# Attention with the values stationary in four column strips, fp32 unsplit, inside a three-stage decoder layer

## The chip, the cores and the metric

One Trainium2 chip, one core. The metric is the device time of one execution of the whole program in microseconds (us); less is better.

## What is computed

A pre-norm decoder layer on x of shape (16, 256, 512): causal self-attention with rotary positions (16 heads of 32), then a long-convolution mixing with a context, then a mixture of two experts of eight. All of it is fp32. The change touches the attention only:

```python
qkv = x @ Wqkv.T + bqkv                      # x is layer-normed
q, k = _rope(q), _rope(k)
att = jnp.einsum('bhqd,bhkd->bhqk', q, k) * scale
att = jax.nn.softmax(jnp.where(causal, att, -jnp.inf), axis=-1)
y = jnp.einsum('bhqk,bhkd->bhqd', att, v)
y = y.transpose(0, 2, 1, 3).reshape(b, t, c) @ Wo.T + bo
```

## The kernel before

It runs attention, convolution and experts one after the other. The attention (function `attention`, lines 114 to 677) is written by hand on raw engines with semaphores. Precision comes from splitting: an operand is kept as a rounded high part and the remainder (type fp32r), and a product is the sum hi·hi, hi·lo, lo·hi.

**Pipeline over batches.** `schedule` (L103) calls `body(b0, b1, b2, b3)` for n = 0 to 17, and on each engine one body serves four batches at different stages: b0 = n + 1 is loaded and normed, b1 = n is projected to q, k, v, b2 = n - 1 goes through scores, softmax and values, b3 = n - 2 through the output projection. A body has twelve steps s = 0 to 11. In step s the batch b2 has unit u = s. A group g of four heads has three units: u = 3g takes queries 0 to 127 of all four heads against 128 keys, 3g+1 and 3g+2 take queries 128 to 255 of two heads each against 256 keys (`unit`, L183).

**A step on TensorE** (`body`, L663): scores of unit s into `s_bank`; `turn_probs` of unit s-1 (four transposes, L565); `general`, the step's piece of other work; `values` of unit s-2. `general` (L610) is x transposes of b1 in steps 0 and 1 (L593), the v projection in 2 and 9, the q and k projections in 3, 5, 7, 8 (24 matmuls each), y transposes of b3 in 4 and 6 (L652), the output projection in 10 and 11 (12 matmuls each). A step with a projection is called heavy here, one without light: light are 0, 1, 4 and 6.

**The other engines** follow the same steps, each in its own program order. VectorE (DVE) takes maxima of the scores (L444), ScalarE (ACT) the exponentials with row sums (L334). The turned probabilities are split by `p_high` on ACT (L342) and `p_low` on DVE (L452). `values` (L568) has the probabilities as stationary operand, 128x128, and the split v (`v_split`) as moving operand: per block 64 columns with p_hi and 32 columns with p_lo, so y comes out with queries on partitions. `cross` (ACT, L348) and `combine` (DVE, L459, L463) add the parts, `scale_y` (GpSimd, POOL, L283) multiplies by the inverse row sums into `y_rows`; y is then turned (L652), and ACT and DVE make `yT_hi` (L381) and `yT_lo` (L503) with the bias of v.

**Rotary and the stack.** After a q or k projection (`AFTER_QK`), ACT copies it out (L373), DVE multiplies by sine (L495), POOL by cosine and adds (L300, L302); at `ROTATED` ACT and DVE split it (`r_hi` L360, `r_lo` L481). Then SyncE (SP) issues three DMAs (L240) that stack it into `q_stack` or `k_stack`. Pieces i = 0, 1 (q and k of groups 0, 1) are waited for by the scores of unit 0, pieces i = 2, 3 by those of unit 6 (L548 to L550). SP's queue in a body: load of the residual `x_res` (L226), load of x (L230, waits for the x transposes), the four stacks, the two stores of `x_mid` (L244).

Of the kernel before, what the change touches and what calls it, by code (L numbers as in the profile page):

```python
# [28 lines left out]
P = 128  # L29
# [84 lines left out]
def attention(nc, x, Wqkv, bqkv, Wo, bo, cos_t, sin_t, ssm_kernel, ssm_D, x_mid, taps_d):  # L114
# [3 lines left out]
    with ExitStack() as ctx:  # L118
# [8 lines left out]
        y_rows, x_res = w_stage[:, 0:NT, :], w_stage[:, NT:2 * NT, :]  # L127
# [17 lines left out]
        v_split = [sb(f"v_split{i}", [P, NT, NHEAD, 2, HD], F32R) for i in range(2)]  # L145
# [4 lines left out]
        p_hi, p_lo = sb("p_hi", [P, 2, 512], F32R), sb("p_lo", [P, 2, 512], F32R)  # L150
        y_cross, y_sum = sb("y_cross", [P, NT, GH, HD]), sb("y_sum", [P, NT, GH, HD])
# [21 lines left out]
        v_done, v_hi_done, v_lo_done = sem("v_done"), sem("v_hi_done"), sem("v_lo_done")  # L173
        yt_done, yt_hi_done, yt_lo_done = sem("yt_done"), sem("yt_hi_done"), sem("yt_lo_done")
# [3 lines left out]
        pt_done, p_hi_done, p_lo_done, pv_done = sem("pt_done"), sem("p_hi_done"), sem("p_lo_done"), sem("pv_done")  # L178
        cross_out, inv_done, ysum_done, y_done = sem("cross_out"), sem("inv_done"), sem("ysum_done"), sem("y_done")
# [20 lines left out]
        AFTER_QK = (4, 6, 8, 9)  # L200
        ROTATED = (6, 8, 10, 11)
# [5 lines left out]
        def _(sp):  # L207
# [13 lines left out]

            def body(b0, b1, b2, b3):
# [8 lines left out]
                if b1:  # L231
                    ge(sp, scores_done, b1.n * 12 - 12)
                    for i in range(4):
                        stack, low, high = (q_stack, 64, (0, 32)) if i % 2 == 0 else (k_stack, 32, (0, 64))
                        g0 = 2 * (i // 2)
                        sp.wait_ge(r_hi_done, b1.n * 4 + (i + 1))
                        sp.wait_ge(r_lo_done, b1.n * 4 + (i + 1))
                        for at, src in ((high[0], r_hi), (high[1], r_hi), (low, r_lo)):
                            dst = stack[b1.parity][at:at + HD].rearrange("d (r g) t -> d r g t", r=GH)[:, :, g0:g0 + 2, :]
                            sp.dma_start(dst.bitcast(F32), src[:, i % 2, :].bitcast(F32)).then_inc(stacked[b1.parity][i], 16)  # L240
# [9 lines left out]
        def _(pool):  # L250
# [23 lines left out]
            pool.tensor_tensor(taps_lo[:, 0:C], taps_backwards, taps_hi[:, 0:C].bitcast(F32), ALU.subtract).then_inc(taps_built, 1)  # L274
            pool.wait_ge(const_loaded, 16 * CONST_LOADS)

            def scale_y(b, g):
                pool.wait_ge(ysum_done, b.n * 4 + (g + 1))
                if g == 0:
                    ge(pool, yt_done, b.n * 2)  # L280
                out = y_rows.rearrange("p t (h d) -> p t h d", d=HD)[:, :, 4 * g:4 * g + 4, :]
                inv = view(inv_sum[:], 4 * g, [[NHEAD, NT], [1, GH], [0, HD]])
                pool.tensor_tensor(out, y_sum[:], inv, ALU.mult).then_inc(y_done, 1)  # L283

            def body(b0, b1, b2, b3):
                for s in range(12):
# [4 lines left out]
                    if s == 2 and b3:  # L291
                        scale_y(b3, 3)
                    if s in (5, 8, 11) and b2:
                        scale_y(b2, (s - 5) // 3)
# [14 lines left out]
        def _(act):  # L309
# [29 lines left out]
            def p_high(b, u):  # L339
                act.wait_ge(pt_done, b.n * 12 + (u + 1))  # L340
                ge(act, pv_done, b.n * 12 + (u - 1))
                act.activation(p_hi[:, u % 2, :], t_bank[u % 2][:], ACT.Copy).then_inc(p_hi_done, 1)  # L342

            def cross(b, g):
                act.wait_ge(pv_done, b.n * 12 + (3 * g + 3))
                ge(act, ysum_done, b.n * 4 + g)
                src = y_bank[:].rearrange("p (t h w d) -> p t h w d", t=NT, h=GH, w=2)[:, :, :, 1, :]
                act.activation(y_cross[:], src, ACT.Copy).then_inc(cross_out, 1)  # L348

            def body(b0, b1, b2, b3):  # L350
                for s in range(12):
                    bank = g_bank[(s - 1) % 3]
                    if s in ROTATED and b1:
                        i = ROTATED.index(s)
                        act.wait_ge(rot_done, b1.n * 4 + (i + 1))
                        if i < 2:
                            ge(act, stacked[1 - b1.parity][i + 2], (b1.k + b1.parity) * 48)
                        else:
                            act.wait_ge(stacked[b1.parity][i - 2], b1.k * 48 + 48)
                        act.activation(r_hi[:, i % 2, :], q_rot[:, i % 2].rearrange("p m t -> p (m t)"),  # L360
                                       ACT.Copy).then_inc(r_hi_done, 1)
# [14 lines left out]
                    if s in (5, 7) and b3:  # L376
                        t = (s - 5) // 2
                        act.wait_ge(yt_done, b3.n * 2 + (t + 1))
                        ge(act, wo_done, b3.n * 2)
                        for k in range(KT):  # L380
                            ins = act.activation(yT_hi[:, k, t * P:(t + 1) * P], bank[:, k * P:(k + 1) * P],  # L381
                                                 ACT.Identity, bias=bias_v[:, k:k + 1])
                        ins.then_inc(yt_hi_done, 1)
                    if s in (3, 10) and b1:
                        t = (3, 10).index(s)
# [3 lines left out]
                        act.activation(v_split[b1.parity][:, t, :, 0, :], bank[:].rearrange("p (h d) -> p h d", d=HD),  # L389
                                       ACT.Copy).then_inc(v_hi_done, 1)  # L390
                    if s == 2 and b3:
                        cross(b3, 3)
                    if s in (5, 8, 11) and b2:
                        cross(b2, (s - 5) // 3)
                    if s == 0 and b3:
                        p_high(b3, 11)
                    if s >= 1 and b2:
                        p_high(b2, s - 1)
# [6 lines left out]
        def _(dve):  # L405
# [43 lines left out]
            def p_low(b, u):  # L449
                dve.wait_ge(p_hi_done, b.n * 12 + (u + 1))  # L450
                ge(dve, pv_done, b.n * 12 + (u - 1))
                dve.tensor_tensor(p_lo[:, u % 2, :], t_bank[u % 2][:], p_hi[:, u % 2, :].bitcast(F32),  # L452
                                  ALU.subtract).then_inc(p_lo_done, 1)

            def combine(b, g):
                if g == 0:
                    ge(dve, y_done, b.n * 4)
                dve.wait_ge(pv_done, b.n * 12 + (3 * g + 3))
                dve.reciprocal(inv_sum[:, :, 4 * g:4 * g + 4], row_sum[:, :, 4 * g:4 * g + 4]).then_inc(inv_done, 1)  # L459
                dve.wait_ge(cross_out, b.n * 4 + (g + 1))  # L460
                ge(dve, y_done, b.n * 4 + g)
                src = y_bank[:].rearrange("p (t h w d) -> p t h w d", t=NT, h=GH, w=2)[:, :, :, 0, :]
                dve.tensor_tensor(y_sum[:], src, y_cross[:], ALU.add).then_inc(ysum_done, 1)  # L463

            def body(b0, b1, b2, b3):
                for s in range(12):
                    if b2:
                        maxima(b2, s)
                    if s == 2 and b3:
                        combine(b3, 3)  # L470
                    if s in (5, 8, 11) and b2:
                        combine(b2, (s - 5) // 3)
                    if s == 0 and b3:
                        p_low(b3, 11)
                    if s >= 1 and b2:
                        p_low(b2, s - 1)
                    bank = g_bank[(s - 1) % 3]
                    if s in ROTATED and b1:
                        i = ROTATED.index(s)
                        dve.wait_ge(r_hi_done, b1.n * 4 + (i + 1))  # L480
                        dve.tensor_tensor(r_lo[:, i % 2, :], q_rot[:, i % 2].rearrange("p m t -> p (m t)"),  # L481
                                          r_hi[:, i % 2, :].bitcast(F32), ALU.subtract).then_inc(r_lo_done, 1)
# [15 lines left out]
                    if s in (5, 7) and b3:  # L498
                        t = (s - 5) // 2
                        dve.wait_ge(yt_hi_done, b3.n * 2 + (t + 1))  # L500
                        for k in range(KT):
# [1010 lines left out]
```

## Time and profile before

| | us |
|---|---|
| median of 3 runs (2819.05 to 2827.80) | 2823.43 |
| the profiled execution | 2820.54 |
| its span, first to last instruction | 2818.8 |
| busy in the span: TensorE / VectorE / ScalarE / GpSimd | 2638.2 / 1435.6 / 1152.1 / 838.0 |
| granted clock of TensorE, mean, share of full speed | 0.97 |

In time the attention takes the span up to about 873 us, the convolution to about 1400 us, the experts the rest. PE is TensorE's matmuls; they are pipelined, so the duration of one in a row is a latency, and the cost of one in a stream is the distance between two starts. `attn_bank<-v_split,p_lo` names the output, the moving operand, and the stationary one. "128*128 128x64" is the part of the array in use and the moving operand's shape.

### The profile page before, as it was taken

What the parts mean: (1) busy time and instruction counts of PE and PEld (TensorE: products, weight loads), DVE (VectorE), ACT (ScalarE), POOL (GpSimd) and SP (SyncE); (2) the same over time, 40 slices, a digit from 0 to 9 for tenths busy, and PEclk for the clock granted to TensorE, in tenths of its full rate; (3) what the DMA queues carried; (4) which work ended last, traced back from release to release, by engine and by line L of the source; (5) the groups of instructions that cost most, each with busy time, mean ns of one, the idle gap of its engine ahead of it and who ended that gap; (6) DMA issues with size and microseconds to landing.
All of it is one profiled execution on the core that took longest, in us unless ns stands there. A gap on an engine that the chain in (4) does not pass through costs nothing. (4 is left out here: it accounts for less than half of the span.)

```text
span 2818.8 us, 44059 instructions
## 1 busy us (share of the span) xinstructions
PE 2638.2 (94%) x14984; PEld 2300.8 (82%) x14984; DVE 1435.6 (51%) x2819; ACT 1152.1 (41%) x2829; POOL 838.0 (30%) x770
## 2 busy tenths in 40 slices
PE   6999999999996888888699999999999999999998
PEld 5888888888885777777678888888888888888887
DVE  5777878778764999999732211222121221112211
ACT  4665666666654555555342222222222222222222
POOL 2433323333225999999400000000081000000000
PEclk8899999999977999999799999999999999999999
DMA  6464664646532444444343110111122111011100
GB/s 138 72 106 87 95 106 82 98 88 96 99 61 83 131 130 139 129 139 129 130 141 118 60 50 11 60 60 60 67 83 75 60 60 60 7 53 60 60 15 15
DMA packets 129943, 233.68 MB, mean 83 GB/s; under 512 B 12312, under 2 KB 20792, under 8 KB 129824
## 3 DMA queue, kind: packets, MB, share of 16 engines
q1 hardware_dynamic: 125104, 223.12, 32.9%
q0 software_dynamic: 2560, 8.39, 0.9%
q8 instruction: 80, 1.31, 0.2%
q10 hardware_dynamic: 2160, 0.53, 0.1%
q14 instruction: 39, 0.32, 0.0%
HBM read 131.18 MB, written 50.50 MB: 64 GB/s over the span
## 5 line engine op out<-in xcount | busy, mean ns | idle before, releaser
L1406 DVE TENSOR_TENSOR h_lo<-hid,h_hi 128x512 fp32r<-128x512 f32 x256 | 183.0, 715 | 1077.7 <-ACT h_hi L1340 1077.7
L1336 ACT ACTIVATE hid<-moe_bank,b_cols 128x512 f32<-128x512 f32 x256 | 176.6, 690 | 1023.4 <-PE moe_bank L748 1023.3
L746 PE MATMUL moe_bank<-z_hi,w_hi 128*128 128x512 f32 x1024 | 399.4, 390 | 2.8 <-DVE w_lo L1392 2.8
L746 PE MATMUL moe_bank<-w_hi,h_hi 128*128 128x512 f32 x1024 | 398.5, 389 | 1.3 <-DVE h_lo L1406 1.3
L747 PE MATMUL moe_bank<-z_lo,w_hi 128*128 128x512 f32 x1024 | 399.2, 390 | 0.0
L748 PE MATMUL moe_bank<-z_hi,w_lo 128*128 128x512 f32 x1024 | 399.1, 390 | 0.0
L748 PE MATMUL moe_bank<-w_hi,h_lo 128*128 128x512 f32 x1024 | 398.4, 389 | 0.0
L747 PE MATMUL moe_bank<-w_lo,h_hi 128*128 128x512 f32 x1024 | 398.3, 389 | 0.0
L746 PE MATMUL conv_bank<-kv_hi,taps_hi 128*128 128x320 f32 (+1 forms) x640 | 203.7, 318 | 45.1 <-DVE terms L1016 20.6
L334 ACT ACTIVATE probs<-attn_bank,neg_max 128x128 f32<-128x128 f32 (+1 forms) x512 | 209.6, 420 | 61.2 <-DVE neg_max L447 60.5
L746 PEld LDWEIGHTS moe_bank<-z_hi,w_hi 128*128 128x128 f32 x1024 | 192.8, 188 | 43.0 <-issue 2.9
L746 PEld LDWEIGHTS moe_bank<-w_hi,h_hi 128*128 128x128 f32 x1024 | 192.1, 188 | 41.5 <-DVE h_lo L1406 1.8
L748 PEld LDWEIGHTS moe_bank<-z_hi,w_lo 128*128 128x128 f32 x1024 | 192.7, 188 | 40.2
L747 PEld LDWEIGHTS moe_bank<-z_lo,w_hi 128*128 128x128 f32 x1024 | 192.8, 188 | 40.0
L748 PEld LDWEIGHTS moe_bank<-w_hi,h_lo 128*128 128x128 f32 x1024 | 192.3, 188 | 40.0
L747 PEld LDWEIGHTS moe_bank<-w_lo,h_hi 128*128 128x128 f32 x1024 | 192.2, 188 | 40.0
L444 DVE TENSOR_REDUCE row_max<-attn_bank 128x2 f32<-128x512 f32 (+1 forms) x192 | 132.5, 690 | 125.4 <-PE attn_bank L555 75.8
L747 PE MATMUL conv_bank<-kv_lo,taps_hi 128*128 128x320 f32 (+1 forms) x640 | 190.8, 298 | 0.0
L748 PE MATMUL conv_bank<-kv_hi,taps_lo 128*128 128x320 f32 (+1 forms) x640 | 190.5, 298 | 0.0
L1016 DVE TENSOR_TENSOR terms<-conv_bank,qT 128x256 f32<-128x256 f32 (+1 forms) x640 | 187.1, 355 | 5.5 <-PE conv_bank L748 5.5
L342 ACT ACTIVATE p_hi<-attn_bank 128x512 fp32r<-128x512 f32 x192 | 116.2, 605 | 156.8 <-PE attn_bank L565 156.7
L859 POOL TENSOR_TENSOR terms<-terms 128x512 f32<-128x512 f32 x128 | 166.4, 1310 | 41.4 <-DVE terms L1016 36.4
(188 smaller groups left out, 5720.9 us busy)
## 6 DMA issues: line engine op xcount, KB each, us to landing
q_stack<-r_hi SPq DMA_DIRECT2D x64, 256.0 KB, 5.6
k_stack<-r_hi SPq DMA_DIRECT2D x64, 256.0 KB, 5.9
z_hi<-zT_d SPq DMA_DIRECT2D x16, 1024.0 KB, 7.4
z_lo<-zT_d SPq DMA_DIRECT2D x16, 1024.0 KB, 9.4
x_rows<-x_d SPq DMA_DIRECT2D x16, 1024.0 KB, 8.2
x_in<-in_x SPq DMA_DIRECT2D x16, 512.0 KB, 4.3
q_stack<-r_lo SPq DMA_DIRECT2D x32, 256.0 KB, 7.0
k_stack<-r_lo SPq DMA_DIRECT2D x32, 256.0 KB, 7.2
```

The costliest lines, as they stand in the source:

```text
L334: ins = act.activation(probs[:, u % 2, cols], s_bank[u % 2][:, cols], ACT.Exp, bias=neg_max[:, u, j:j + 1], scale=SCALE, accum_out=row_sum ...
L342: act.activation(p_hi[:, u % 2, :], t_bank[u % 2][:], ACT.Copy).then_inc(p_hi_done, 1)
L444: dve.tensor_reduce(row_max[:, u % 2, 0:nh], s_bank[u % 2][:].rearrange("p (h k) -> p h k", h=nh), AX.X, ALU.max).then_inc(max_done, 1)
L746: pe.matmul(out, lhs[0], rhs[0], start=first, stop=False)
L747: pe.matmul(out, lhs[0], rhs[1], start=False, stop=False)
L748: return pe.matmul(out, lhs[1], rhs[0], start=False, stop=last)
L859: pool.tensor_tensor(t[:, :, a * P:(a + 1) * P], t[:, :, a * P:(a + 1) * P], t[:, :, b * P:(b + 1) * P], ALU.add).then_inc(S["half_summed" ...
L1016: ins = dve.tensor_tensor(out, y, m, ALU.mult)
L1336: act.activation(hid[:, j % 2, :], h_bank[j % 4][:], ACT.Gelu_apprx_tanh, bias=b1_cols[:, e, j:j + 1]).then_inc(h_bank_free, 1)
L1406: dve.tensor_tensor(h_lo[:, j % 2, :], hid[:, j % 2, :], h_hi[:, j % 2, :].bitcast(F32), ALU.subtract).then_inc(h_low, 1)
```

## The change

- `values`: v is stationary, unsplit fp32, 128 keys by the 32 columns of one head; the turned probabilities (one fp32 copy, `probsT`) are the moving operand, 128 queries. Head r of a group writes partitions 32r to 32r+31 of `y_bank`, so y comes out turned. `p_low`, `v_split`'s low part, `cross`, the `y_sum` addition, `scale_y` and the y transposes go.
- The inverse row sums are made as soon as a group's exponentials are done (`invert`, DVE, steps 0, 3, 6, 9), spread to 128x128 per query half by POOL in the same step (`spread_inv`), turned on TensorE into the transposes' bank in steps 1, 4, 7, 10 (`turn_inv`, two transposes) and copied by ACT there (`inv_copy`); DVE multiplies y by them in steps 2, 5, 8, 11 (`normalise`), and ACT and DVE split the product one step later (`y_high`, `y_low`, 128x256 each). Where such a step number lies before the group's first one, it serves the last group of b3 (`group_at`).
- Steps: v projection in 2 and 10, q and k projections in 3, 6, 7, 9, output projection in 4 and 5. Light steps are 0, 1, 8 and 11. The rotary pieces are split in steps 6, 9, 10 and, for i = 3, step 0 of the next body, and stacked from there (`rotated`, `stack_up`); SP's queue becomes x_res, x, stack 3 of b2, the x_mid stores, stacks 0 to 2 of b1.
- In the convolution only a semaphore's name changes.

```diff
-        y_rows, x_res = w_stage[:, 0:NT, :], w_stage[:, NT:2 * NT, :]
+        x_res = w_stage[:, NT:2 * NT, :]
-        v_split = [sb(f"v_split{i}", [P, NT, NHEAD, 2, HD], F32R) for i in range(2)]
+        v_rows = [sb(f"v_rows{i}", [P, NT, NHEAD, HD]) for i in range(2)]
...
+        QK_AT = (3, 6, 7, 9)
+        AFTER_QK = (4, 7, 8, 10)
+        ROTATED = (6, 9, 10)
+        def group_at(s, first, b2, b3):
+            if (s - first) % 3 or (s >= first and not b2) or (s < first and not b3):
+                return None
+            return (b2, (s - first) // 3) if s >= first else (b3, (s - first) // 3 + 4)
...
+                if b2:
+                    stack_up(b2, 3)
                 if b3:
                     for t in range(NT):
                         sp.wait_ge(x_mid_done, b3.n * 2 + (t + 1))
...
+                if b1:
+                    ge(sp, scores_done, b1.n * 12 - 12)
+                    for i in range(3):
+                        stack_up(b1, i)
...
+            def spread_inv(b, g):
+                pool.wait_ge(inv_done, b.n * 4 + (g + 1))
+                ge(pool, inv_turned, b.n * 4 + g)
...
+            def probs_out(b, u):
+                act.wait_ge(pt_done, b.n * 12 + (u + 1))
+                ge(act, pv_done, b.n * 12 + (u - 1))
+                act.activation(probsT[:, u % 2, :], t_bank[u % 2][:], ACT.Copy).then_inc(pt_out, 1)
+            def inv_copy(b, g):
+                act.wait_ge(inv_turned, b.n * 4 + (g + 1))
+            def y_high(b, g):
+                act.wait_ge(y_normed, b.n * 4 + (g + 1))
+            def rotated(b, i):
+                act.wait_ge(rot_done, b.n * 4 + (i + 1))
+                if i < 2:
+                    ge(act, stacked[1 - b.parity][i + 2], (b.k + b.parity) * 48)
+                else:
+                    act.wait_ge(stacked[b.parity][i - 2], b.k * 48 + 48)
...
+            def normalise(b, g):
+                dve.wait_ge(inv_out, b.n * 4 + (g + 1))
+                dve.wait_ge(pv_done, b.n * 12 + (3 * g + 3))
+                dve.tensor_tensor(y_norm[:], y_bank[:, 0:T], inv_rows[:], ALU.mult).then_inc(y_normed, 1)
...
-                for j, r in enumerate(heads):
-                    col = (qt * GH + r) * 2 * HD
-                    for k in range(nb):
+                for k in range(nb):
+                    for j, r in enumerate(heads):
                         blk = slice((j * nb + k) * P, (j * nb + k + 1) * P)
-                        pe.matmul(y_bank[:, col:col + 2 * HD], p_hi[:, u % 2, blk],
-                                  v[:, k, 4 * g + r].rearrange("p w d -> p (w d)"), start=(k == 0), stop=False)
-                    for k in range(nb):
-                        blk = slice((j * nb + k) * P, (j * nb + k + 1) * P)
-                        ins = pe.matmul(y_bank[:, col:col + HD], p_lo[:, u % 2, blk], v[:, k, 4 * g + r, 0, :],
-                                        start=False, stop=(k == nb - 1))
+                        ins = pe.matmul(y_bank[r * HD:(r + 1) * HD, qt * P:(qt + 1) * P], v[:, k, 4 * g + r, :],
+                                        probsT[:, u % 2, blk], start=(k == 0), stop=(k == nb - 1))
...
+            def turn_inv(b, g):
+                pe.wait_ge(inv_spread, b.n * 4 + (g + 1))
+                pe.wait_ge(pt_out, b.n * 12 + (3 * g + 3))
+                for t in range(NT):
+                    ins = pe.transpose(t_bank[(3 * g + 2) % 2][:, t * P:(t + 1) * P], inv_wide[:, t, :], ident[:])
```

## Rows read from the trace of the kernel before

**Rows 1.** Windows, eleven batches: length, busy PE, PEld, DVE, ACT, POOL; PEclk, DMA, GB/s.
```profile
204.32:758.15 553.83, 528.34 (x3918) 491.61 (x3917) 429.93 (x870) 345.83 (x1144) 195.29 (x275) 0.98 0.57 94
```
**Rows 2.** Timeline of PE: start, length, line, operands, count, idle before and its releaser.
```profile
405.02 0.19 PE L582 MATMUL attn_bank<-v_split,p_hi 128*128 128x64 f32 x1
...
405.83 0.39 PE L553 MATMUL attn_bank<-mask_b,ident_b 128*128 128x512 bf16 x1
...
406.46 0.62 PE L565 MATMUL attn_bank<-ident,probs 128*128 128x128 f32 x4
406.92 0.60 PE L593 MATMUL attn_bank<-ident,x_in 128*128 128x128 f32 x4
407.28 0.39 PE L582 MATMUL attn_bank<-v_split,p_hi 128*128 128x64 f32 x2
...
408.17 0.36 PE L555 MATMUL attn_bank<-k_stack,q_stack 96*128 96x256 f32 x1
...
409.31 0.65 PE L565 MATMUL attn_bank<-ident,probs 128*128 128x128 f32 x4 [0.45 <-ACT probs L334]
...
416.80 0.37 PE L530 MATMUL attn_bank<-xT_hi,wT_hi 128*128 128x256 f32 x1
...
419.75 0.30 PE L582 MATMUL attn_bank<-v_split,p_hi 128*128 128x64 f32 x2
```
**Rows 3.** Groups of PE by shape, 300 to 700 us: count, busy us, mean ns, idle.
```profile
L582 PE MATMUL attn_bank<-v_split,p_hi 128*128 128x64 f32 x384 | 74.6, 263 | 0.0
```
**Rows 4.** Waits, 300 to 703 us: total us, times, longest.
```profile
PE attn_bank L565 <- ACT probs L334: 17.8, 24, 2.0
```
**Rows 5.** Groups by shape of ACT, DVE and POOL, 300 to 703 us.
```profile
L334 ACT ACTIVATE probs<-attn_bank,neg_max 128x256 f32<-128x256 f32 x128 | 59.6, 472 | 28.4 <-DVE neg_max L447 28.1
L342 ACT ACTIVATE p_hi<-attn_bank 128x512 fp32r<-128x512 f32 x96 | 58.1, 606 | 70.5 <-PE attn_bank L565 70.5
...
L452 DVE TENSOR_TENSOR p_lo<-attn_bank,p_hi 128x512 fp32r<-128x512 f32 x96 | 65.8, 686 | 13.9 <-ACT p_hi L342 13.7
L495 DVE TENSOR_TENSOR q_sin<-q_rot,sin_s 64x512 f32<-64x512 f32 x64 | 48.6, 759 | 1.4
L444 DVE TENSOR_REDUCE row_max<-attn_bank 128x2 f32<-128x512 f32 x65 | 44.8, 689 | 18.1 <-PE attn_bank L558 17.6
L481 DVE TENSOR_TENSOR r_lo<-q_rot,r_hi 128x512 fp32r<-128x512 f32 x32 | 27.8, 867 | 0.0
...
L300 POOL TENSOR_TENSOR q_rot<-q_rot,cos_s 128x512 f32<-128x512 f32 x32 | 41.4, 1292 | 72.6 <-DVE q_sin L495 72.6
```
**Rows 6.** Timeline of SP at piece i = 1 of one batch.
```profile
441.75 1.19 SPq L240 DMA_DIRECT2D k_stack<-r_hi  x2
442.99 0.61 SPq L240 DMA_DIRECT2D k_stack<-r_lo  x1
```
**Rows 7.** DMA issues, median us to landing: that piece, then piece i = 3.
```profile
k_stack<-r_lo SPq DMA_DIRECT2D x1, 256.0 KB, 6.8
...
k_stack<-r_lo SPq DMA_DIRECT2D x1, 256.0 KB, 8.6
```
**Rows 8.** Windows, columns as in rows 1, around one clock drop and in body 16.
```profile
422.00:425.40 3.40, 2.34 (x22) 2.13 (x21) 3.25 (x8) 2.29 (x10) 0.00 (x0) 1.00 0.00 0
425.40:428.80 3.40, 3.40 (x18) 3.40 (x18) 3.33 (x10) 2.34 (x8) 2.92 (x4) 0.51 0.00 0
...
814.00:845.00 31.00, 28.61 (x127) 25.84 (x128) 15.07 (x35) 16.04 (x62) 3.58 (x3) 0.51 0.06 19
```
**Rows 9.** The one unsplit fp32 product, L1435: count, min/median/max ns, first and last start.
```profile
L1435 PE MATMUL moe_bank<-tile_sum,ones x2: 351/356/361, 1403.5 to 1403.7; 128*128 128x8 f32 x2
```
**Rows 10.** Timeline of PE at the attention's end, columns as in rows 2.
```profile
854.16 0.38 PE L586 MATMUL attn_bank<-v_split,p_lo 128*128 128x32 f32 x2
856.26 1.94 PE L652 MATMUL attn_bank<-ident,w_stage 128*128 128x128 f32 x8 [1.72 <-POOL w_stage L283]
859.74 0.80 PE L530 MATMUL attn_bank<-woT_hi,yT_hi 128*128 128x512 f32 x1 [1.54 <-DVE yT_lo L503]
```

More of the change, by code:

```diff
@@ L220, in _, with stack_up @@
             sp.dma_start(taps_d[1], taps_lo.bitcast(F32)).then_inc(taps_stored, 16)
+            def stack_up(b, i):
+                stack, low, high = (q_stack, 64, (0, 32)) if i % 2 == 0 else (k_stack, 32, (0, 64))
+                g0 = 2 * (i // 2)
+                sp.wait_ge(r_hi_done, b.n * 4 + (i + 1))
+                sp.wait_ge(r_lo_done, b.n * 4 + (i + 1))
+                for at, src in ((high[0], r_hi), (high[1], r_hi), (low, r_lo)):
+                    dst = stack[b.parity][at:at + HD].rearrange("d (r g) t -> d r g t", r=GH)[:, :, g0:g0 + 2, :]
+                    sp.dma_start(dst.bitcast(F32), src[:, i % 2, :].bitcast(F32)).then_inc(stacked[b.parity][i], 16)
             def body(b0, b1, b2, b3):
@@ L230, in body @@
                     sp.dma_start(x_in[:], x[row].rearrange("(t p) c -> p t c", p=P)).then_inc(x_loaded, 16)
[L231 to L240, printed above, removed]
+                if b2:
+                    stack_up(b2, 3)
                 if b3:
@@ L290, in body @@
                         pool.tensor_tensor(x_res, x_res, bo_both, ALU.add).then_inc(res_biased, 1)
[L291 to L294, printed above, removed]
+                    now = group_at(s, 3, b2, b3)
+                    if now:
+                        spread_inv(*now)
                     if s in AFTER_QK and b1:
@@ L353, in body @@
                     if s in ROTATED and b1:
[L354 to L361, printed above, removed]
+                        rotated(b1, ROTATED.index(s))
+                    if s == 0 and b2:
+                        rotated(b2, 3)
                     if s in (1, 2) and b1:
@@ L375, in body @@
                         ins.then_inc(qk_out, 1)
[L376 to L385, printed above, removed]
+                    if s in (3, 11) and b1:
+                        t = (3, 11).index(s)
                         act.wait_ge(v_done, b1.n * 2 + (t + 1))
@@ L388, in body @@
                             ge(act, pv_done, b1.n * 12 - 12)
[L389 to L394, printed above, removed]
+                        act.activation(v_rows[b1.parity][:, t], bank[:].rearrange("p (h d) -> p h d", d=HD), ACT.Copy).then_inc(v_out, 1)
                     if s == 0 and b3:
-                        p_high(b3, 11)
+                        probs_out(b3, 11)
                     if s >= 1 and b2:
-                        p_high(b2, s - 1)
+                        probs_out(b2, s - 1)
+                    now = group_at(s, 4, b2, b3)
+                    if now:
+                        inv_copy(*now)
+                    now = group_at(s, 6, b2, b3)
+                    if now:
+                        y_high(*now)
                     if b2:
@@ L447, in maxima, with invert, y_low, rotated @@
                 dve.tensor_scalar(neg_max[:, u, 0:nh], row_max[:, u % 2, 0:nh], -SCALE, None, ALU.mult).then_inc(neg_done, 1)
[L449 to L457, printed above, removed]
-                dve.wait_ge(pv_done, b.n * 12 + (3 * g + 3))
[L459 to L463, printed above, removed]
+            def invert(b, g):
+                dve.wait_ge(exp_done, b.n * 12 + (3 * g + 3))
+                ge(dve, inv_spread, b.n * 4 + (g - 3))
+                dve.reciprocal(inv_sum[:, :, 4 * g:4 * g + 4], row_sum[:, :, 4 * g:4 * g + 4]).then_inc(inv_done, 1)
+            def normalise(b, g):
+                dve.wait_ge(inv_out, b.n * 4 + (g + 1))
+                dve.wait_ge(pv_done, b.n * 12 + (3 * g + 3))
+                ge(dve, yt_lo_done, b.n * 4 + g)
+                dve.tensor_tensor(y_norm[:], y_bank[:, 0:T], inv_rows[:], ALU.mult).then_inc(y_normed, 1)
+            def y_low(b, g):
+                dve.wait_ge(yt_hi_done, b.n * 4 + (g + 1))
+                dve.scalar_tensor_tensor(out=yT_lo[:, g, :], in0=y_norm[:], scalar=bias_v[:, g:g + 1],
+                                         in1=yT_hi[:, g, :].bitcast(F32), op0=ALU.add, op1=ALU.subtract).then_inc(yt_lo_done, 1)
+            def rotated(b, i):
+                dve.wait_ge(r_hi_done, b.n * 4 + (i + 1))
+                dve.tensor_tensor(r_lo[:, i % 2, :], q_rot[:, i % 2].rearrange("p m t -> p (m t)"),
+                                  r_hi[:, i % 2, :].bitcast(F32), ALU.subtract).then_inc(r_lo_done, 1)
             def body(b0, b1, b2, b3):
@@ L468, in body @@
                         maxima(b2, s)
[L469 to L476, printed above, removed]
+                    now = group_at(s, 3, b2, b3)
+                    if now:
+                        invert(*now)
+                    now = group_at(s, 5, b2, b3)
+                    if now:
+                        normalise(*now)
                     bank = g_bank[(s - 1) % 3]
+                    now = group_at(s, 6, b2, b3)
+                    if now:
+                        y_low(*now)
                     if s in ROTATED and b1:
[L479 to L482, printed above, removed]
+                        rotated(b1, ROTATED.index(s))
+                    if s == 0 and b2:
+                        rotated(b2, 3)
                     if s in (1, 2) and b1:
@@ L670, in body @@
                         turn_probs(b2, s - 1)
+                    now = group_at(s, 4, b2, b3)
+                    if now:
+                        turn_inv(*now)
                     general(s, b1, b3)
```

146 lines of the change are left out of this document (57 added, 89 removed).

## The prediction

> **What bounds the kernel now.** I read the windows first. Eleven batches of the attention take 553.83 us, 50.35 us each, and TensorE is busy 95% of that, VectorE 78%, ScalarE 62%, GpSimd 35% [rows 1]. So TensorE's stream sets the time here, and convolution and experts are not touched by the change. The waits come next: TensorE stands still for the exponentials 17.8 us in 403 us, which is 2.2 us a batch [rows 4]. The timeline shows where: the scores of unit 0 begin at 405.83, its probabilities are turned at 409.31 after a wait of 0.45 [rows 2]. In that time TensorE had only a light step's work. In a heavy step a projection of 24 matmuls with 256 columns takes 2.95 us (416.80 to 419.75) and covers the chain through maxima and exponentials. Last the clock: after the stretch 422.0 to 425.4, with a wait in it, TensorE was granted half speed, 1.2 instead of 2.4 GHz, for 3.4 us, and it stayed there for 31 us in body 16, where nearly all steps are light [rows 8]. Over the eleven batches the mean is 0.98 [rows 1]: some 4% of the time at half speed, so about 1 us lost per batch.
>
> **Values.** A block of eight matmuls takes 0.81 us (405.02 to 405.83), or 0.89 where its first weight load isn't hidden (407.28 to 408.17) [rows 2]; 12 blocks a batch, 10.0 us at a mean of 0.84. The distance between starts is 0.11 us though only 64 or 32 columns stream, so the loads of 128 stationary columns set it. The count of 384 for L582 in some eight batches is 48 a batch, four a block [rows 3], and L586 adds as many.
> The new block has four products. The only plain fp32 product in the trace, a single call at L1435, is recorded as two matmuls [rows 9]; so the block has eight again, with 32 stationary columns and 128 moving ones. No row shows such a matmul with 128 columns, nor any strip of the array. Price of one matmul: at least half of a 256-column one, 0.06 us (2.95/24 = 0.12, halved), at most two such, 0.24. I take 0.12, that of 256 columns of fp32r: two recorded matmuls replace a split product's three, so each has about twice the work of one pass.
> How many run side by side: from none, 8 x 0.12 = 0.96 us, to all strips at once. In the latter case a unit with four heads takes 2 x 0.12 and one with two heads, four rounds, 4 x 0.12, a mean of 0.40. The starts in the timeline follow the code's order. If that holds, the two matmuls of one product share a strip and come after each other, and only the second of one product can run beside the first of the next: 5 x 0.12 = 0.60 us. I take this, and 0.40 and 0.96 as ends. It saves 12 x (0.84 - 0.60) = 2.9 us a batch.
>
> **Turned sums.** Eight transposes of y go, eight of the inverse sums come: nothing on TensorE. Two waits are new on it: `turn_inv` waits for POOL's spread, behind it stand the step's general work and values. The inversion is ready about 2 us into steps 0, 3, 6, 9; POOL's rotary pair of 2 x 1.29 us [rows 5] ahead of it in step 8 ends before step 9 does. I cost this at nothing; without the slack of about 0.7 us in step 10 it would cost its delay once a batch. `inv_copy` puts some 0.4 us on ACT ahead of the exponentials of steps 1, 4, 7, 10; `y_high` 0.47 (as the 256-column L334 [rows 5]) ahead of those of 0, 3, 6, 9. In heavy steps the projection hides both.
>
> **DVE and ACT.** `p_low` goes, 12 x 0.69 us a batch [rows 5], with two low halves of v, and `combine` shrinks; ACT loses `cross`. DVE isn't the bound. The values come two steps after their probabilities, so they gain nothing either way: nil.
>
> **Steps.** The projections are the same, moved. Light are now 11, 0 and 1 in a row, and 8. What TensorE does between a unit's scores and its turning gets shorter by 0.24 us, while the chain stays.
> Step 1: from scores 0 to turning it was 3.48 us in the trace [rows 2]; `y_high` adds 0.4. TensorE has scores 0.63, turning 0.46, x transposes 0.36, values 0.6, scores 0.5, in all 2.55 us, so a wait of 1.3.
> Step 2 waits about 0.5 (`inv_copy` in the chain), step 9 about 0.6 (the copy of the projection, two exponentials with their sums; behind light step 8).
> Step 0: scores 0 need stack 1, which is now split in step 9 instead of 8. From the start of step 7: the copied projection, sines 2 x 0.76, cosine and sum 2 x 1.29 [rows 5] end at about 5.8 us; the high half waits its turn on ACT behind the exponentials of step 8 (7.4), `y_low` and the low half (0.87) follow on DVE, whose `y_low` waits for ACT's 0.61 copy of the probabilities of unit 8: 10.5. Issue to landing of the three DMAs took 1.24 + 6.8 = 8.0 us at best [rows 6, 7], so 18.5. TensorE needs for steps 7 to 11 about 4.7 + 1.5 + 5.2 + 4.6 + 1.5 = 17.5 us: a wait of some 1.0 to 1.2. On ACT the split of piece 3 waits for the same landing, and behind it the probabilities of unit 11 and the exponentials of unit 0.
> Waits in sum 3.5 us against 2.2: 1.3 lost. Piece 3's stack is issued after the x load in step 1, and its need in step 6 is over 15 us later: nothing. The x_mid stores now stand ahead of stack 0 on SP, which has two steps of slack: nothing.
> **Clock.** Left as it is, about 1 us a batch: step 4, which set off the drop at 425, becomes heavy, but three light steps now stand in a row.
>
> **Ends.** Body 16 has cheap steps at half clock [rows 8]: ten blocks, each 2 x 0.24 shorter, 4.8 us. At the end the last value matmul starts at 854.16, the output projection at 859.74 [rows 10]; with y coming out turned, three operations of 0.4 us and their signals are left of these 5.6, about 4 less.
>
> **Sum.** Per batch -2.9 + 1.3 = -1.6 us, 14 full batches -22, the ends with body 1 about -10: -32 us. On the profiled execution's 2820.5 this is 2788.5; that execution lies 2.9 below the median of 2823.4, from which I forecast 2791.
>
> **Rivals.**
> *Strips in turn.* If the strips don't run beside each other, the change doesn't do what it says: 0.96 a block, +1.4 us a batch, waits down to 1.6 (-0.6), +0.8 x 14, ends nil: 2833. For it: no row shows two matmuls that share the array. Against it: their operands touch disjoint columns.
> *The array empties at each change of width.* A block begins and ends with one, twice 0.19 us, the whole length of a 64-column matmul at 405.02 [rows 2]: 0.60 + 0.38 = 0.98, again about 2835; with strips in turn too 1.34, +6 - 0.9 us a batch, about 2890, slower. It decides from a block of about 0.9 on, where saved work and added waits cancel. No row has such a change, so the trace neither supports nor excludes it.
> The Trainium skill, in "TensorEngine Tiling (Array Packing)", Key Properties, states this rule: a change of the tiling mode, not just of the tile, drains TensorE. By that rule the block would be the 0.98 above, if strips overlap, and the sum about 2835. No run here shows it.
> *All strips at once.* 0.40 a block, -5.3 us, but waits up to about 4.8 (+2.6), since the stack is then clearly late: -2.7 x 14 - 13: 2772. The Trainium skill, in "TensorE: Matmul & The Clock Gate", Part 3, Measured speedup vs the span model, gives 2.38 times for three column strips; 0.96 / 2.38 = 0.40 would be this case, an estimate from that page.
> *The stack or the clock takes it back.* Piece 3's stack landed 8.6 instead of 6.8 us after its last issue when another was under way [rows 7]; if piece 1's does, 1.8 x 14 = 25 us: 2816. One more half-clock stretch a batch (3.4 us, 1.7 lost [rows 8]) costs 24: 2815.
>
> **Numbers.** The forecast (2770 to 2808) 0.42; all strips at once 0.12; stack or clock 0.20, half of it still below 2815; strips in turn or emptying 0.17, 0.13 of it above 2832; both 0.09. A measurement here can tell about 0.3% (8.5 us) from no change. Faster 0.42 + 0.12 + 0.10 = 0.64, same 0.10 + 0.04 = 0.14, slower 0.13 + 0.09 = 0.22. The range runs from 2757 (all strips at once, no dearer waits) to 2842, beyond strips in turn or emptying; what lies outside is mainly the case of both.
>
> **What would show it.** The distance from the first value matmul to the next scores: 0.6, 0.4 or 0.96 and more. Starts of matmuls on different strips closer than 0.12 show overlap; a gap on either side of the block shows emptying. Scores 0 waiting for `k_stack<-r_lo` about 1 us shows the stack, longer waits or PEclk under 0.97 the takers-back. I am wrong if the block is over 0.9, or if TensorE waits at `turn_inv`.

## The result and the profile after

The changed kernel takes 2808.05 us, median of four executions, against 2823.35: ratio 0.9943, interval 0.9931 to 0.9955. It is faster by 15.3 us, where 32 were forecast. The profiled execution, 2802.26 us with a span of 2800.6, is the fastest of the four; the others lie between 2807.8 and 2810.1.

The windows of eleven batches, columns as in [rows 1]:

```profile
206.79:745.98 539.19, 497.31 (x3917) 408.27 (x3917) 341.11 (x672) 337.93 (x1100) 202.62 (x275) 0.97 0.58 96
```

That is 49.02 us a batch against 50.35. TensorE is busy 92% of it instead of 95%, so it waits more, and VectorE 63% instead of 78%. Busy and idle apart, a batch has 45.21 us of busy time where it had 48.03, and 3.81 us of idle time where it had 2.32. The waits of TensorE from 300 to 703 us, columns as in [rows 4]:

```profile
PE attn_bank L588 <- DVE y_norm L474: 18.5, 17, 1.1
PE attn_bank L558 <- DMA k_stack<-r_lo: 9.8, 9, 1.1
PE attn_bank L572 <- ACT probs L348: 4.0, 6, 0.9
```

The wait for the exponentials of [rows 4], 17.8 us, is down to 4.0; two others of 18.5 and 9.8 us have come. The timeline of TensorE from the end of step 9 into step 1 of the next body shows where, columns as in [rows 2]:

```profile
442.82 0.28 PE L537 MATMUL attn_bank<-xT_hi,wT_lo 128*128 128x256 f32 x1
443.03 0.63 PE L588 MATMUL attn_bank<-probsT,v_rows 128*32 128x128 f32 x8
443.59 0.39 PE L560 MATMUL attn_bank<-k_stack,q_stack 96*128 96x256 f32 x1
...
448.76 0.61 PE L572 MATMUL attn_bank<-ident,probs 128*128 128x128 f32 x4
450.50 0.42 PE L588 MATMUL attn_bank<-probsT,v_rows 128*32 128x128 f32 x8 [1.13 <-DVE y_norm L474]
451.99 0.38 PE L558 MATMUL attn_bank<-mask_b,ident_b 128*128 128x512 bf16 x1 [1.07 <-DMA k_stack<-r_lo]
...
453.18 1.06 PE L602 MATMUL attn_bank<-ident,x_in 128*128 128x128 f32 x4
454.17 1.07 PE L588 MATMUL attn_bank<-probsT,v_rows 128*32 128x128 f32 x8
455.17 0.58 PE L560 MATMUL attn_bank<-k_stack,q_stack 96*128 96x256 f32 x1
```

A block of values with two heads takes 0.56 us (443.03 to 443.59); one with four heads takes 0.36 where nothing delays it. At full clock the mean over a batch's twelve is 0.49, against 0.84 before. In step 11 the block waits 1.13 us for `y_norm`, and the next scores wait 1.07 for stack 1. Afterwards x transposes and the block take 0.99 and 1.00 us instead of 0.53 and 0.56. The windows show the clock there (columns as before):

```profile
449.50:452.90 3.40, 1.33 (x16) 1.10 (x17) 0.92 (x4) 2.16 (x6) 0.51 (x1) 1.00 1.08 126
452.90:456.30 3.40, 3.40 (x21) 2.44 (x19) 1.97 (x5) 2.87 (x11) 0.61 (x1) 0.50 1.06 127
203.80:210.60 6.80, 5.80 (x30) 4.79 (x31) 2.76 (x6) 3.50 (x12) 0.62 (x1) 0.50 0.92 152
```

After the stretch with both waits TensorE was granted half speed, 1.2 GHz. The third row is the same place some batches earlier, with twice the length. In the kernel before the drop came elsewhere, after a wait in step 5 [rows 8], and the mean clock of the eleven batches was about the same, 0.98 [rows 1] against 0.97.

### The profile page after: what moved, and what is told of

It reads as the page before. It is cut to its first block, busy times and chain, and to the rows that moved or that the text cites. A ratio compares the mean times of both kernels' runs of the same rounds, so it can differ in the third digit from the quotient of the medians.

```text
span 2800.6 us, 43648 instructions
## 1 busy us (share of the span) xinstructions
PE 2587.6 (92%) x14984; PEld 2174.0 (78%) x14984; DVE 1303.9 (47%) x2531; ACT 1142.3 (41%) x2765; POOL 845.3 (30%) x771
## 4 chain that ended last, share of the span: by engine, by line
PE 50%; DMA 0%; DVE 0%; ACT 0%; issue 0%; SPq 0%; DVEq 0%; ACTq 0%
PE moe_bank L741 17%; PE moe_bank L742 17%; PE moe_bank L743 17%; DMA w_stage<-in_w 0%; DVE w_lo L1387 0%; ACT L1331 0%; SPq L1254 0%; SPq L1258 0%; DVE x_rows L1418 0%; ACT w_hi L1317 0%; DVE h_lo L1401 0%; SPq L1246 0%; ACT hid L1331 0%; ACT h_hi L1335 0%; DVE tile_sum L1350 0%
## 5 line engine op out<-in xcount | busy, mean ns | idle before, releaser
L356 ACT ACTIVATE probsT<-attn_bank 128x512 f32<-128x512 f32 x192 | 114.8, 598 | 196.2 <-PE attn_bank L572 196.2
```

The source lines that it names most:

```text
L356: act.activation(probsT[:, u % 2, :], t_bank[u % 2][:], ACT.Copy).then_inc(pt_out, 1)
```

## The experiments

Two theories. The first: new waits, for `y_norm` and for stack 1, took the gain. The rival: the clock took it, or the array's change of width, or the reordering. Experiments 1 to 6 and 8 start from the changed kernel, 7 and 9 build on 3, and 10 on the kernel before. Times are medians, and ratios are to the kernel before in the same job; 4 and 5 are single executions. "Changed" is 2808.05.

**1. The normalisation ahead of the maxima on VectorE.** TensorE's values of steps 8 and 11 wait until `normalise` has read the one bank of y, and on VectorE that stood behind the step's maxima, which wait for the step's scores.

```diff
+                    now = group_at(s, 5, b2, b3)
+                    if now:
+                        normalise(*now)
                     if b2:
                         maxima(b2, s)
...
-                    now = group_at(s, 5, b2, b3)
-                    if now:
-                        normalise(*now)
```

> On VectorE, normalise stands ahead of the step's maxima instead of behind them; nothing else. Theory (new waits took the gain back): the values of steps 8 and 11 wait about 1.1 us each for y_norm (18.5 us in 403); both waits go. In step 8 a wait for the exponentials of unit 8 of about 0.5 comes in their place, in step 11 the wait for stack 1 grows by as much as is saved, so 0.5 to 0.6 us a batch, 8 us: about 2800. Rival (the gain went into half-clock stretches or into changing the array's width): the waits are only a symptom, no change, 2808.

Measured 2795.95, ratio 0.9904 (0.9887 to 0.9920): 12 us. The waits, 300 to 703 us:

```profile
PE attn_bank L558 <- DMA k_stack<-r_lo: 20.5, 9, 2.3
PE attn_bank L572 <- ACT probs L348: 5.4, 10, 0.8
```

The wait for `y_norm` is gone, and the wait for stack 1 has grown from 9.8 to 20.5 us: in step 11 the one hid behind the other, as expected, and by itself stack 1 is 2.3 us late. The clock didn't bring this gain: over the eleven batches its mean is 0.96 here, lower than in the changed kernel.

**2. The low half of rotary piece 1 ahead of the maxima.** In the changed kernel VectorE made it at 441.75, behind `y_low`, in 1.78 us, and SP issued the stack at 443.61, 4.6 us after step 9 began; the last piece, issued at 444.84, landed 7.0 us later. The timelines of DVE and SP in the changed kernel:

```profile
441.75 1.78 DVE L483 TENSOR_TENSOR r_lo<-q_rot,r_hi 128x512 fp32r<-128x512 f32 x1
...
443.61 1.19 SPq L237 DMA_DIRECT2D k_stack<-r_hi  x2
444.84 0.60 SPq L237 DMA_DIRECT2D k_stack<-r_lo  x1
```

Its DMA issues, the last column the median from issue to landing in us:

```profile
k_stack<-r_lo SPq DMA_DIRECT2D x1, 256.0 KB, 7.0
```

```diff
+                    if s == 9 and b1:
+                        rotated(b1, 1)
                     if b2:
                         maxima(b2, s)
...
-                    if s in ROTATED and b1:
+                    if s in ROTATED and s != 9 and b1:
```

> On VectorE in step 9, the low half of rotary piece 1 is made ahead of the maxima and of y_low instead of behind them, so that stack 1 is issued about 2.8 us earlier. Theory: scores 0 no longer wait about 1.1 us for k_stack, 1.0 x 14 = 14 us: about 2794; the wait of step 11 for y_norm stays. Rival (the transfer is bound by the DMA queue, not by its issue): landing moves less than the issue and the time stays at 2808.

Measured 2773.05, ratio 0.9824 (0.9808 to 0.9841): 35 us, about twice what the wait's length promised (9.8 us in 403, 1.2 a batch, 17 in 14 batches). In its new place the low half takes 0.69 us, not 1.78. The waits, 300 to 703 us:

```profile
PE attn_bank L590 <- DVE y_norm L474: 17.5, 16, 1.1
PE attn_bank L574 <- ACT probs L348: 7.7, 9, 1.4
```

The window of the eleven batches:

```profile
196.38:721.98 525.60, 488.82 (x3919) 401.80 (x3918) 327.73 (x672) 336.83 (x1100) 202.36 (x275) 0.99 0.61 99
```

The stack is issued 1.7 us after step 9 begins and nobody waits for it. The wait for `y_norm` is as long as before, but the mean clock has risen from 0.97 to 0.99. In these eleven batches TensorE is busy 8.5 us less with the same matmuls (488.82 against 497.31) and idle 5.1 us less: so part of the gain is speed, and it goes with the clock.

**3. Both.** The two edits together.

> Both edits of e1 and e2. Theory: the two waits, of step 11 for y_norm and of scores 0 for stack 1, hide each other, so together they give more than their sum: 2.5 us a batch, 36 us, about 2772. If they are independent, 8 + 14 = 22 us, about 2786. Rival clock: about 2805.

Measured 2764.40, ratio 0.9793 (0.9776 to 0.9809): 44 us; 12 and 35 make 47, so about the sum, not more than it, though experiment 1's rows show that one wait hid behind the other. The second edit alone had already brought most of the clock back, so less of it was left to win. The waits, 300 to 703 us:

```profile
PE attn_bank L574 <- ACT probs L348: 17.9, 33, 0.9
```

The window of the eleven batches, 46.95 us each, at a mean clock of 1.00:

```profile
195.95:712.40 516.45, 490.90 (x3918) 400.62 (x3917) 350.93 (x672) 332.92 (x1100) 200.71 (x275) 1.00 0.62 101
```

**4. One strip.** All heads on the first strip, one head after the other.

```diff
-                for k in range(nb):
-                    for j, r in enumerate(heads):
+                for j, r in enumerate(heads):
+                    for k in range(nb):
...
-                        ins = pe.matmul(y_bank[r * HD:(r + 1) * HD, qt * P:(qt + 1) * P], v[:, k, 4 * g + r, :],
+                        ins = pe.matmul(y_bank[0:HD, qt * P:(qt + 1) * P], v[:, k, 4 * g + r, :],
```

> All heads write the first strip's partitions, one head after the other, so no two matmuls of a block are on different strips; the sums of different heads overwrite each other, so the attention's output is not the reference's. Theory (strips run side by side): a block takes 8 x 0.11 = 0.88 us and more instead of 0.36 and 0.56, +0.4 x 12 a batch less about 1.8 us of waits that shrink, +2.6 x 14 = 36 us, about 2840. Rival (the gain of the block is due to the short stationary operand alone, not to strips): block and time as in the changed kernel.

Measured 2846.7 in one execution. The timeline of one block:

```profile
442.93 1.06 PE L588 MATMUL attn_bank<-probsT,v_rows 128*32 128x128 f32 x8
443.93 0.38 PE L560 MATMUL attn_bank<-k_stack,q_stack 96*128 96x256 f32 x1
```

1.00 us instead of 0.56: the strips do run side by side, and without them this values product is slower than the split one of the kernel before. The strips are worth 0.5 x 192 = 96 us of TensorE's stream, of which 39 reach the time: with the longer blocks no wait for stack 1 is left from 300 to 703 us, and the mean clock of the eleven batches is 1.00.

**5. Heads outside, strips as they are.** Only the swapped loops of experiment 4.

> The changed kernel with the loops of values swapped, head outside and key block inside, so that in units of two heads the four matmuls of one head follow each other on one strip. Theory (a strip's matmuls come one after the other, those of another strip beside them, whatever the order in the code allows): a two-head block gets longer than 0.56, up to 0.78 us if only the last matmul of one head meets the first of the next (7 rounds of 0.11), and the four-head block stays at 0.36; 2 to 10 us slower in all. Rival (the array takes matmuls of different strips in any order): block at 0.56, time 2808.

Measured 2807.4 in one execution, the block:

```profile
438.41 0.64 PE L588 MATMUL attn_bank<-probsT,v_rows 128*32 128x128 f32 x8
438.98 0.38 PE L560 MATMUL attn_bank<-k_stack,q_stack 96*128 96x256 f32 x1
```

0.57 us. The theory falls: four matmuls of one strip in a row in the code don't keep the other strip's from running beside them. Whether the compiler or the array orders them so isn't shown. The total is the changed kernel's median, 2808.05.

**6. The new values in the old steps.** The steps, SP's order and the rotary pieces' places of the kernel before, with `yT` kept twice.

```diff
-        QK_AT = (3, 6, 7, 9)
-        AFTER_QK = (4, 7, 8, 10)
-        ROTATED = (6, 9, 10)
+        QK_AT = (3, 5, 7, 8)
+        AFTER_QK = (4, 6, 8, 9)
+        ROTATED = (6, 8, 10, 11)
...
-                if s in (4, 5) and b3:
-                    t = s - 4
+                if s in (10, 11) and b3:
+                    t = s - 10
```

> The new values, inverse sums and normalisation, but the steps, SP's order and the rotary pieces' steps as in the kernel before (v in 2 and 9, q and k in 3, 5, 7, 8, output projection in 10 and 11; light are 0, 1, 4, 6); yT is kept twice, since the output projection now comes after the next batch's first group. Theory (the values saved 4.1 us a batch and the reordered steps gave most of it back): stack 1 is early, normalise stands in heavy steps; waits 2.2 + 1.0, entry 0.7: -2.4 us a batch, 14 x 2.4 = 34 us, about 2788, faster than the changed kernel. Rival (the reordering is needed, the steps give and the values don't): at or above 2808; clock rival: four light steps with shorter work set off more half-clock stretches than before (27 us in 11 batches), 2800 to 2815.

Measured 2802.09, ratio 0.9923 (0.9906 to 0.9941). The waits:

```profile
PE attn_bank L566 <- ACT probs L346: 27.9, 25, 1.9
PE attn_bank L590 <- POOL w_stage L295: 7.6, 7, 1.1
```

Neither theory: the reordering is not needed, but neither did it take the gain. The shorter block opens as much waiting in the old order, 3.5 us a batch for the exponentials, and `turn_inv` waits for POOL there. The eleven batches take 553.26 us, as long as in the kernel before (553.83): what is gained lies ahead of them and behind. A wait for `y_norm` is not among these waits, since all the steps of `normalise` are heavy here; so it belongs to the moved steps, not to the values.

**7. The exponentials first on ScalarE**, on top of 3.

```diff
+                    if b2:
+                        exps(b2, s)
                     if s == 0 and b3:
                         probs_out(b3, 11)
...
-                    if b2:
-                        exps(b2, s)
```

> On top of e3_both: on ScalarE the exponentials of a step stand ahead of the copy of the turned probabilities, of inv_copy and of y_high. Theory (what is left, 17.9 us of waits for the exponentials in 403, comes from the chain on ScalarE in light steps): waits fall from 2.2 to about 1 us a batch, 16 us: about 2748. Rival (the chain through VectorE's maxima sets these waits): 2764, no change; if the copies come too late, waits of the values for probsT, slower.

Measured 2853.48, ratio 1.0107 (1.0079 to 1.0135), slower than the kernel before:

```profile
PE attn_bank L573 <- ACT inv_rows L361: 28.0, 8, 4.2
PE attn_bank L573 <- ACT probs L348: 19.5, 22, 1.6
```

The theory missed that `inv_copy` and `y_high` then come late as well; TensorE waits up to 4.2 us for the first.

**8. The waits filled.** Twelve matmuls a batch more, unread, in the waits of steps 8 and 11.

```diff
+            def fill():
+                for k in range(KT):
+                    pe.matmul(g_bank[2][:], wT_hi[:, k, 0:P], wT_hi[:, k, 0:C], start=(k == 0), stop=(k == KT - 1))
...
                     general(s, b1, b3)
+                    if s in (8, 11) and b1 and b2:
+                        fill()
...
+                    if s == 11 and b1 and b2:
+                        fill()
```

> The changed kernel with twelve matmuls more a batch (fp32r, 128x512, 0.23 us each), whose result nobody reads: four ahead of the values in step 8, four ahead of and four behind those in step 11, where TensorE waits about 1.1 us for y_norm twice and 1.1 for stack 1. Nothing is made faster. Theory (what the waits cost beyond their length is the clock: half speed follows the stretches around them, 30.7 us in the eleven batches): the half-clock time falls to below 10 us, 1 us a batch is won back, 14 us, about 2794; a little less where the fill sticks out of a wait. Rival (the half-clock stretches come from elsewhere, as the light steps 0 and 1): half-clock time stays near 30 us and the time at 2808 or above.

Measured 2784.66, ratio 0.9864 (0.9847 to 0.9880): more work, and 23 us faster than the changed kernel. The windows of the start and of the eleven batches, 48.40 us each; the start of the changed kernel is the one row of the fence behind it:

```profile
0.00:201.54 201.54, 172.47 (x1260) 142.45 (x1261) 119.29 (x225) 112.05 (x329) 73.47 (x120) 0.95 0.59 106
201.54:733.90 532.36, 518.23 (x4051) 420.94 (x4049) 335.44 (x672) 338.12 (x1100) 203.25 (x275) 1.00 0.60 98
```

```profile
0.00:206.79 206.79, 167.07 (x1223) 139.81 (x1224) 119.33 (x225) 111.94 (x329) 73.30 (x120) 0.91 0.58 104
```

In the eleven batches the mean clock is 1.00. The profiled execution is 18.1 us shorter than that of the changed kernel: 6.8 in the eleven batches, 5.3 ahead of them, where the clock is 0.95 instead of 0.91, and the other 6.0 behind, half of them in convolution and experts, which the edit doesn't touch. The edit speeds no operation that TensorE waits for, it only fills the waits; what is won is speed elsewhere. So half speed after the waits costs the changed kernel time beyond their length. Whether it costs more than in the kernel before is another question (experiment 10).

**9. The best version.** On top of 3, only the copy of the turned probabilities behind the exponentials.

```diff
-                    if s == 0 and b3:
-                        probs_out(b3, 11)
-                    if s >= 1 and b2:
-                        probs_out(b2, s - 1)
...
                     if b2:
                         exps(b2, s)
+                    if s == 0 and b3:
+                        probs_out(b3, 11)
+                    if s >= 1 and b2:
+                        probs_out(b2, s - 1)
```

> On top of e3_both: on ScalarE only the copy of the turned probabilities moves behind the step's exponentials; inv_copy and y_high stay ahead of them, since e7 lost to T waiting up to 4.2 us for inv_copy. Theory (ScalarE's order sets the waits of light steps): in steps 9 and 0 the exponentials start up to 0.6 earlier, 0.5 to 1 us a batch, 7 to 14 us: 2750 to 2757. Rival (the chain through VectorE sets them, or the copy is then missed by the values): 2764 or slower.

Measured 2753.43, ratio 0.9751 (0.9734 to 0.9767), 70 us below the kernel before. The waits, 300 to 703 us:

```profile
PE attn_bank L574 <- ACT probs L348: 16.2, 34, 0.6
```

The window of the eleven batches, 46.55 us each:

```profile
195.57:707.65 512.08, 491.17 (x3919) 399.85 (x3918) 351.81 (x672) 329.51 (x1101) 204.09 (x275) 1.00 0.62 102
```

**10. The kernel before, filled.** Four such matmuls in step 5.

```diff
+                    if s == 5 and b1 and b2:
+                        pe.wait_ge(v_lo_done, b1.n * 2 + 1)
+                        for k in range(KT):
+                            pe.matmul(g_bank[2][:], wT_hi[:, k, 0:P], wT_hi[:, k, 0:C], start=(k == 0), stop=(k == KT - 1))
                     if s == 0 and b3:
                         turn_probs(b3, 11)
```

> The kernel before with four matmuls more a batch (fp32r, 128x512, result unread) in step 5, ahead of the turning of unit 4, where TensorE waits 0.8 to 2.0 us for the exponentials. Theory (half speed follows the stretch around such a wait): the 27 us of half-clock time in eleven batches fall to below 10, 1 us a batch, 14 us: about 2809, so that before and after lose the same to the clock and their difference of 15 us is that of values and waits. Rival (the kernel before drops its clock for other reasons): 2823 or above.

Measured 2819.97, ratio 0.9990 (0.9981 to 1.0000): no change that can be told.

```profile
209.08:756.47 547.39, 529.58 (x3962) 488.67 (x3961) 434.76 (x870) 345.62 (x1144) 202.82 (x275) 0.99 0.57 95
```

The clock rises from 0.98 to 0.99 and a batch falls from 50.35 to 49.76, 6.4 us in the eleven batches, where filling won 6.8 in the changed kernel. But the total moves by 3 us, not 14 or 23: here the profiled execution reaches the eleven batches 4.8 us later (209.08 against 204.32), in experiment 8 it did so 5.3 us earlier. So in the eleven batches both kernels lose about the same to the clock; why filling doesn't help the start of this one isn't shown.

## Why the prediction was wrong

The forecast was 2791, the sign was right, and the size is off by a factor of two: 15.3 us instead of 32. Two steps of it carry the miss. Under "Turned sums" the wait of `values` for `y_norm` was put at nothing, and experiment 1 won 12 us by removing it. And of the sum's terms "the ends with body 1 about -10" was the most mis-sized: about -1 was measured, in part because the same wait stands at the ends too. Step by step:

- **What bounds.** Held: TensorE's stream, and waits in light steps.
- **The sum per batch.** TensorE's busy time fell by 2.8 us a batch where the values were to save 2.9, and its idle time rose by 1.5 where 1.3 was forecast: -1.33 instead of -1.6. That this came so near is luck in part, as the next four points show.
- **Values.** The direction was right, the overlap undersized: 0.49 us a block instead of 0.60. What failed here is "only the second of one product can run beside the first of the next". Experiment 5 shows that code order doesn't limit the strips, and without the 0.09 of its way out (next point) a block takes the 0.40 of "all strips at once". The price of one matmul, 0.12, nearly held: on one strip the starts are 0.11 apart (experiment 4).
- **A cost I put at nothing.** From the last projection matmul to the first on a strip it is 0.21 us (442.82 to 443.03), against 0.12 between projection matmuls. From the last one on a strip to the scores it is 0.20 (the rows behind this point), against 0.11 between two on one strip. So each change of width costs 0.09, and a block 0.18, half of what the rival "the array empties" put at 2 x 0.19. With the way in a block takes 0.49 + 0.09 = 0.58: my 0.60 was near because two errors cancel. The Trainium skill, in "TensorEngine Tiling (Array Packing)", Key Properties, states that a change of the tiling mode drains TensorE. The trace agrees as far as a gap of 0.09 on either side goes; whether it is the emptying or a weight load that isn't hidden is not shown.

```profile
443.39 0.27 PE L588 MATMUL attn_bank<-probsT,v_rows 128*32 128x128 f32 x1
443.59 0.39 PE L560 MATMUL attn_bank<-k_stack,q_stack 96*128 96x256 f32 x1
```

- **Turned sums.** "Two waits are new on it" was an omission: I went through the waits of `turn_inv` and `inv_copy`, not through the one of `values` on `y_normed`, which stands in the code in place of `ysum_done`. In light steps nothing covers it: 18.5 us in 403, 2.2 us a batch (experiment 1: 12 us). In the kernel before, the steps that had this wait were heavy. Its trace shows the wait where nearly all steps are light, in the last batches (758.15 to 873.08 us, columns as in [rows 4]). `turn_inv` waited for nothing, as forecast.

```profile
PE attn_bank L582 <- DVE y_sum L463: 2.4, 3, 1.3
```

- **Steps.** For stack 1 a wait of 1.0 to 1.2 was forecast and 1.07 measured, but that is luck: the low half took 1.78 us instead of 0.87, and the waits for `y_norm` held TensorE back ahead of it. Without them stack 1 is waited for 2.3 us (experiment 1). The waits of 1.3, 0.5 and 0.6 for the exponentials were too large, because the other two come first and cover the chain; they made 0.5 us a batch together (4.0 in 403). In sum 3.9 us of waits a batch against the forecast 3.5.
- **Clock.** "Left as it is, about 1 us a batch" held in the eleven batches. The kernel before has eight stretches of 3.4 us at half speed in them, 27 us. The changed one has two of 6.8 and five of 3.4, of which 3.0 lie ahead of the first batch: 28 us. Ahead of the eleven batches the mean clock is 0.91 in both kernels, and behind them, up to the convolution, the changed one has the higher. So the clock didn't take the gain back, and neither did a late landing of the stack, which came 7.0 us after its last issue. The rival "the stack or the clock takes it back" came within 7 us with 2815, but not by its mechanism. What half speed costs the changed kernel could be won on top: experiment 8 has 2784.66, past the forecast. The windows of the kernel before, ahead of its eleven batches and behind them, then of the changed one behind them (ahead is the last row of experiment 8):

```profile
0.00:204.32 204.32, 175.38 (x1217) 160.96 (x1218) 146.29 (x275) 111.44 (x335) 73.57 (x119) 0.91 0.58 104
758.15:873.08 114.93, 101.58 (x630) 91.41 (x628) 65.28 (x141) 57.76 (x202) 23.43 (x22) 0.82 0.37 68
```

```profile
745.98:853.05 107.07, 87.93 (x624) 67.23 (x622) 48.26 (x101) 55.42 (x188) 24.02 (x22) 0.88 0.40 71
```

- **Strips in turn.** Experiment 4 is this rival: a block of 0.99 where 0.96 was put, and 2846.7. By its own terms, +0.8 x 14 on 2823.4, the rival's time would have been 2835, not 2833.
- **Ends.** About 10 us were forecast. In the profiled executions the eleven batches are 14.6 us shorter, the start ahead of them is 2.5 longer (206.79 against 204.32), what lies behind, to the convolution's first TensorE work, is 7.9 shorter (107.07 against 114.93), and convolution and experts, which the change doesn't touch, are 1.8 longer. Start and end hold three more full batches, -4.0 at 1.33 each, so -1.4 is left for the ends. The two waits stand here too: at the start 17.3 us for stack 1 instead of 9.4, and 7.7 for `y_norm`, where `y_sum` made 0.9; behind, 5.0 for `y_norm` instead of 2.4. At the very end the output projection follows the last block after 3.0 us instead of 5.6, where I had 4 less:

```profile
836.85 1.07 PE L588 MATMUL attn_bank<-probsT,v_rows 128*32 128x128 f32 x8
839.88 0.77 PE L535 MATMUL attn_bank<-woT_hi,yT_hi 128*128 128x512 f32 x1 [1.96 <-DVE yT_lo L478]
```

What stays open: why the first batches of the changed kernel drop their clock for twice as long as later ones, and what the kernel before loses to the clock at its start and end, which experiment 10 left as they were.

## What to carry to other kernels

When an engine's block gets shorter, list every semaphore that the block waits for and ask, step by step, which work covers it; a wait that takes an old one's place in the code is easily passed over, and moving steps can uncover it. On an in-order engine the place of the operation that frees a buffer or feeds a transfer matters more than its length: two moves on VectorE and one on ScalarE won 55 us more on a change that gave 15. And price a wait on TensorE twice, by its length and by the clock after it, as experiments 2 and 8 show. When a sum comes near, look at its terms: here two errors in one block cancelled.

## What was not expected of the hardware

- Twelve unread matmuls of 0.23 us a batch made the kernel 23 us faster, with the mean granted clock of the eleven batches going from 0.97 to 1.00. The drops followed two waits of only 1.1 us each with little TensorE work between them.
- Plain fp32 matmuls with 32 stationary and 128 moving columns, on two strips, take 0.56 us for eight up to the next scores, on four strips 0.36, on one 0.99: 1.8 and 2.7 times. Of each, 0.20 lies between the last one and the scores, 0.09 more than between two on one strip, and the way from a projection to the first one is 0.09 longer than between two of the projection. The order of heads and key blocks in the code made no difference to the block (0.57).
- A 128x512 subtraction on VectorE, the low half of a rotary piece, took 0.68 us in most places, but 1.78 for piece 1 in step 9, in 15 of the 16 batches, beside GpSimd's work on the other half of the same tile. Put ahead of the maxima it took 0.69 (experiment 2). The cause was not tested.
